# A graph attention kernel: loads, masks and q products in another order, score sums added by GpSimd, count stores all from the sync engine

**Profiler page.** One profiled execution on the slowest core, in us unless ns is written; L12 is line 12 of the kernel. 1 busy time (PEld: TensorE's weight loads), 2 busy tenths in 40 slices (PEclk: granted clock), 3 DMA queues, 4 the chain that ended last, 5 costly groups with the idle time before them and its releaser, 6 DMA issues.

```text
span 2877.2 us, 73967 instructions
## 1 busy us (share of the span) xinstructions
PE 2149.3 (75%) x15819; PEld 1747.0 (61%) x15819; DVE 2085.7 (72%) x6432; ACT 1032.3 (36%) x2105; POOL 1452.9 (50%) x1458
## 2 busy tenths in 40 slices
PE   1367877777777777777777887872449998989895
PEld 0257767677667676677676776771437777444443
DVE  4579999999999999999999777771677777121203
ACT  1035555555555555555555555540010000110101
POOL 5156666666666666666666677750028885000000
PEclk9579999999999999999999999995559999999997
DMA  3344444444444444444444444444127776333341
GB/s 65 49 102 114 110 115 113 115 112 114 115 115 113 115 111 115 115 115 112 115 114 115 116 113 114 114 106 74 35 77 225 223 224 208 134 146 139 142 179 35
DMA packets 395382, 344.06 MB, mean 120 GB/s; under 512 B 284796, under 2 KB 325184, under 8 KB 392639
## 3 DMA queue, kind: packets, MB, share of 16 engines
q1 hardware_dynamic: 258367, 231.90, 27.8%
q0 software_dynamic: 69056, 54.09, 8.2%
q10 hardware_dynamic: 67904, 57.34, 7.3%
HBM read 236.91 MB, written 105.21 MB: 119 GB/s over the span
## 4 chain that ended last, share of the span: by engine, by line
DVE 35%; PE 27%; issue 16%; DVEq 12%; SPq 4%; DMA 3%; ACT 1%; POOL 0%; ACTq 0%; POOLq 0%
PE bank L1034 11%; DVE bufR L1299 7%; DVE bufR L1300 7%; PE bank L926 6%; PE bank L917 5%; DVE bufR L1312 4%; DVE qk L1278 3%; DVEq L1469 3%; DVEq L1299 2%; DVE bufR L1307 2%; DMA bufP<-q_table 2%; DVE bufP L1466 2%; DVEq L1300 2%; DVE bufR L1270 1%; DVE part_alpha L1281 1%
## 5 line engine op out<-in xcount | busy, mean ns | idle before, releaser
L563 POOL DMA_INDIRECT xg<-in_x_dram,idx_slot x800 | 983.9, 1230 | 355.1 <-issue 286.8
L917 PE MATMUL bank<-bufR 125*125 125x250 bf16 x1424 | 240.4, 293 | 351.7 <-DVE bufR L1312 189.3
L1300 DVE TENSOR_SCALAR bufR<-iota_pair,mark_mem 125x250 bf16<-125x250 f16 x1424 | 482.8, 342 | 0.0
L1299 DVE TENSOR_SCALAR bufR<-iota_p,mark_mem 125x125 bf16<-125x125 bf16 x1424 | 461.6, 327 | 0.0
L907 PE MATMUL bank<-W2c,bufA 128*125 128x192 f32 x1600 | 423.9, 349 | 1.5 <-DVE bufP L1263 1.5
L917 PEld LDWEIGHTS bank<-bufR 125*125 125x125 bf16 x1424 | 155.6, 142 | 417.9 <-DVE bufR L1312 223.1
L605 POOL TENSOR_TENSOR bufA<-bufR,alpha_em 125x544 f32<-125x544 f32 x224 | 247.9, 1113 | 246.3 <-issue 217.6
L909 PE MATMUL bank<-Wlv,bufA 128*125 128x128 f32 x1600 | 369.9, 315 | 0.0
L908 PEld LDWEIGHTS bank<-Wlk,bufA 128*125 128x125 f32 x1600 | 304.6, 202 | 0.0
L907 PEld LDWEIGHTS bank<-W2c,bufA 128*125 128x125 f32 x1600 | 279.9, 206 | 35.9 <-issue 10.3
L926 PE MATMUL bank<-bufP,bufR 125*125 125x64 bf16 x2688 | 221.5, 238 | 100.7 <-DMA bufP<-q_table 52.2
(11 more groups left out here) (229 smaller groups left out, 3742.8 us busy)
## 6 DMA issues: line engine op xcount, KB each, us to landing
v_table<-bufP SPq DMA_DIRECT2D x200, 272.0 KB
bufR<-v_table SPq DMA_DIRECT2D x112, 272.0 KB, 3.0
bufR<-v_table ACTq DMA_DIRECT2D x112, 272.0 KB, 3.1
alpha_em<-adj SPq DMA_DIRECT2D x9, 3125.0 KB, 11.1
bufA<-adj SPq DMA_DIRECT2D x9, 3125.0 KB, 9.8
bufR<-local_dst SPq DMA_DIRECT2D x224, 125.0 KB, 3.2
adj<-bufR SPq DMA_DIRECT2D x358, 62.5 KB
adj<-bufR ACTq DMA_DIRECT2D x356, 62.5 KB
```

The source lines that it names most:

```text
L563: pool.indirect_dma_start(xg[:, q * G + j, :], None, x, bass.IndirectOffsetOnAxis(ap=idx_slot[:, q, j:j + 1], axis=0)).then_inc(s_x_rows[q ...
L917: mm = pe.matmul(bank[4][0:P, t * PW:(t + 1) * PW], lhsT=ohl[:, k, t, j, :], rhs=ohp[:, k, t, j, :], start=(j == 0), stop=(j == JA - 1))
L1299: dve.tensor_scalar(ohl[:, k, t, j, :], iota_p[0:P, :], loA[:, bass.ds(2 * m + t, 1), j], None, ALU.is_equal)
L1300: oh_pair = dve.tensor_scalar(ohp[:, k, t, j, :], iota_pair[0:P, :], pairA[:, bass.ds(2 * m + t, 1), j], None, ALU.is_equal)
```

**Starting point.**

| what | value |
|---|---|
| time, median of 3 runs | 2877.99 us (2872.33 to 2880.01) |
| the profiled execution | 2878.97 us, span 2877.2 us |
| busy: PE, DVE, ACT, POOL | 2149.3, 2085.7, 1032.3, 1452.9 us |
| DVE busy, 300 to 1200 us | 831.74 of 900 us |
| DVE busy, 1200 to 2000 us | 638.56 of 800 us |
| first transpose for the loop (L886) on the chain that ended last | 155.48 us |

**Reference program.**

```python
q = (x @ Wq).reshape(n, 8, 8)
rad = relu(edge_attr @ W1 + b1) @ W2                  # once for k, once for v
kv  = x[src] * (edge_sh @ Wang.T) @ Wlin * rad        # k: 64 wide, v: 128 wide
alpha = einsum('ehq,qk,ehk->eh', q[dst], Wdot, k)
ealpha = exp(alpha - segment_max(alpha, dst)[dst])
out = segment_sum(ealpha / denom[dst] * v, dst) @ Wout
x = layernorm(x + out)
for i in range(3):
    agg = segment_sum(x[src], dst)
    h = relu(relu((x + agg) @ W1[i] + b1[i]) @ W2[i] + b2[i])
    x = gamma[i] * (h - mean) * rsqrt(var + eps) + beta[i]
x = layernorm(x_after_attention + x)
```

**Modification.** In the prologue, the edge-source loads and the loads of the row ends of `dst` move: the first ones go to ACT's queue, the other source loads behind the walk on SP; the node weights are loaded after the loop; the mask work of DVE moves behind the q tables; the table transposes go two at a time and no longer wait for `W_st`; GpSimd no longer waits for the q table. In the loop, PE does `q_edges` before the second `count`; `add_scores` moves from DVE to the start of GpSimd's next slot, with two buffers of `part_alpha`; the stores of the counts that ACT issued are issued by SP. After the loop, `not_first` is loaded by SP.

```diff
-        part_alpha = sb("part_alpha", [P, G * H])
+        part_alpha = sb("part_alpha", [P, 2, G * H])
...
 # SP, prologue: dst_pair / dst_ends loads were ahead of the weights
-            sp.dma_start(rows_of[:, 0:2, :], src_v[:, 0:2, :]).then_inc(s_idx0, 16)
-            for a, b in IDX:
-                sp.dma_start(rows_of[:, a:b, :], src_v[:, a:b, :]).then_inc(s_idx, 16)
+            sp.wait_ge(s_dpair0, 1)
...
+                sp.dma_start(dst_pair[0:DF, 1:DE + 1], parts_of_rows).then_inc(s_dpair, 16)
...
             sp.wait_ge(s_steps, 1)
...
+            for a, b in IDX[1:]:
+                sp.dma_start(rows_of[:, a:b, :], src_v[:, a:b, :]).then_inc(s_idx, 16)
...
 # SP, slot
                 for m, k, seen in pairs:
-                    if k == 0:
-                        puts(m, k)
+                    puts(m, k)
                 next_row(i, q, g)
...
 # POOL
-            pool.wait_ge(s_qst, 16)
...
+            def add_scores(q, s):
+                c = pool.value_load(walkB[0:1, 0, bass.ds(s, 1)], min_val=0, max_val=NC - 1)
+                pool.wait_ge(s_reduced, s + 1)
+                if not isinstance(s, int) or s >= 1:
+                    pool.wait_ge(s_alpha, s)
+                o = alpha_em[:, bass.ds(c * (G * H), G * H)]
+                pool.tensor_tensor(o, o, part_alpha[:, q, :], ALU.add).then_inc(s_alpha, 1)
+
             def slot(q, g):
+                if not isinstance(g, int) or g >= 1:
+                    add_scores(1 - q, g - 1)
                 if within(g + 2):
                     part3(q, g + 2)
...
 # ACT, prologue
+            act.wait_ge(s_first_dst, 16)
+            act.dma_start(rows_of[:, 0:2, :], src_v[:, 0:2, :]).then_inc(s_idx0, 16)
+            act.dma_start(rows_of[:, IDX[0][0]:IDX[0][1], :], src_v[:, IDX[0][0]:IDX[0][1], :]).then_inc(s_idx, 16)
+            act.wait_ge(s_dpair0, 1)
...
+                for u in range(CUT):
+                    act.dma_start(dst_ends[u:DP - CUT:CUT, :], whole_rows[:, 0:CE:CE - 1]).then_inc(s_dpair, 16)
...
 # ACT, slot
-                for m, k, seen in pairs:
-                    if k == 1:
-                        puts(m, k)
...
 # PE, prologue
-            pe.wait_ge(s_wst, 16 * TERMS)
-            pe.wait_ge(s_identb, 1)
...
-                for k in range(SK[q == QB]):
+                for k in range(0, SK[q == QB], 2):
...
             pe.wait_ge(s_goal, 1)
+            pe.wait_ge(s_wst, 16 * TERMS)
+            pe.wait_ge(s_identb, 1)
...
 # PE, slot
-                for m, k, seen in pairs[1:]:
-                    count(m, k)
                 if within(g + 2):
                     pe.wait_ge(s_xTc, done(g + 2))
                 else:
                     pe.wait_ge(s_qk, g)
                 q_edges(i, q, g)
+                for m, k, seen in pairs[1:]:
+                    count(m, k)
...
 # DVE, scores
+                if not isinstance(s, int) or s >= 2:
+                    dve.wait_ge(s_alpha, s - 1)
+                dve.reduce_sum(part_alpha[:, k, :], qk[:, :, :].rearrange("p j (h k) -> p (j h) k", h=H), axis=AX_X).then_inc(s_reduced, 1)
...
 # DVE, slot
-                add_scores(g, c)
```

More of the change, by code:

```diff
@@ L313, in gnn @@
         block = ctx.enter_context(nc.Block())
+        src_v = src.rearrange("(g p j) -> p g j", p=P, j=G)
+        rows_of = idx_src.rearrange("p (g j) -> p g j", j=G)
         @block.sync
@@ L325, in _ @@
             sp.wait_ge(s_zero, 1)
[L326 to L335, removed]
             loads = [(Wq_sb[:, :], Wq), (Wlk[:, :], Wlin_k), (Wlv[:, :], Wlin_v),
@@ L343, in _ @@
                 sp.dma_start(a, b).then_inc(s_weights, 16)
-            src_v = src.rearrange("(g p j) -> p g j", p=P, j=G)
-            rows_of = idx_src.rearrange("p (g j) -> p g j", j=G)
-            sp.dma_start(rows_of[:, 0:2, :], src_v[:, 0:2, :]).then_inc(s_idx0, 16)
-            for a, b in IDX:
-                sp.dma_start(rows_of[:, a:b, :], src_v[:, a:b, :]).then_inc(s_idx, 16)
+            sp.wait_ge(s_dpair0, 1)
+            parts_of_rows = dst[0:DF * DE].rearrange("(p e) -> p e", e=DE)
+            whole_rows = dst[0:E // CE * CE].rearrange("(r e) -> r e", e=CE)
+            with nc.allow_non_contiguous_dma(reason="one value for each part of a row"):
+                sp.dma_start(dst_pair[0:DF, 1:DE + 1], parts_of_rows).then_inc(s_dpair, 16)
+                sp.dma_start(dst_pair[DF:DF + 1, 1:1 + E - DF * DE], dst[DF * DE:E].rearrange("(p e) -> p e", p=1)).then_inc(s_dpair, 16)
+                sp.dma_start(dst_pair[1:DF + 1, 0:1], parts_of_rows[:, DE - 1:DE]).then_inc(s_dpair, 16)
             sp.wait_ge(s_steps, 1)
@@ L484, in _ @@
             store(IT - 1, 1)
+            for m, k, seen in one_pair(IT - 1, 1):
+                puts(m, k)
             for k in range(2):
@@ L498, in _ @@
             load_q(SB - 1, 1)
+            sp.wait_ge(s_taken, NPAIR + 2)
+            sp.wait_ge(s_alpha, SB - 1)
+            for r in range(CH):
+                sp.dma_start(not_first[r * H:(r + 1) * H, :], pens[1, r * CE:(r + 1) * CE].partition_broadcast(H)).then_inc(s_not_first, 16)
+            sp.dma_start(Wout_sb[:, :], Wout).then_inc(s_node_weights, 16)
+            sp.dma_start(LW1[:, :, :], L_W1.rearrange("l a b -> a l b")).then_inc(s_node_weights, 16)
+            sp.dma_start(LW2[:, :, :], L_W2.rearrange("l a b -> a l b")).then_inc(s_node_weights, 16)
+            with nc.allow_non_contiguous_dma(reason="a column for each layer"):
+                for k, vec in enumerate((L_b1, L_b2, L_gamma, L_beta)):
+                    sp.dma_start(Lvec[:, k, :], vec.rearrange("l a -> a l")).then_inc(s_node_weights, 16)
             over = over_sp["reg"]
@@ L589, in _ @@
             rest1(0, 2)
-            with pool.Fori(0, IT - 2) as i:
+            for g in range(2):
+                slot(g, g)
+            with pool.Fori(1, IT - 2) as i:
                 for q in range(2):
                     slot(q, 2 * i + q)
-            for g in range(NC - 4, NC - 2):
+            for g in range(NC - 4, NC):
                 slot(g % 2, g)
+            add_scores(1, NC - 1)
+            with pool.Fori(IT, SB // 2) as i:
+                for q in range(2):
+                    add_scores(q, 2 * i + q)
             pool.sem_inc(s_weighted, NV)
@@ L613, in _ @@
                 act.sem_inc(s, 2)
+            act.wait_ge(s_first_dst, 16)
+            act.dma_start(rows_of[:, 0:2, :], src_v[:, 0:2, :]).then_inc(s_idx0, 16)
+            act.dma_start(rows_of[:, IDX[0][0]:IDX[0][1], :], src_v[:, IDX[0][0]:IDX[0][1], :]).then_inc(s_idx, 16)
+            act.wait_ge(s_dpair0, 1)
+            whole_rows = dst[0:E // CE * CE].rearrange("(r e) -> r e", e=CE)
+            with nc.allow_non_contiguous_dma(reason="one value for each part of a row"):
+                for u in range(CUT):
+                    act.dma_start(dst_ends[u:DP - CUT:CUT, :], whole_rows[:, 0:CE:CE - 1]).then_inc(s_dpair, 16)
+                act.dma_start(dst_ends[DP - CUT:DP, 0:1], dst[E // CE * CE:E // CE * CE + 1].partition_broadcast(CUT)).then_inc(s_dpair, 16)
             act.wait_ge(s_wangT, 1)
@@ L663, in _ @@
             act.sem_inc(s_narrowed, 2)
[L664 to L685, removed]
             def narrow(m, k, seen):
@@ L740, in _ @@
             act.wait_ge(s_taken, NPAIR + 2)
-            for tile, w, landed in ((not_last, 2, s_not_last), (not_first, 1, s_not_first)):
-                for r in range(CH):
-                    act.dma_start(tile[r * H:(r + 1) * H, :], pens[w, r * CE:(r + 1) * CE].partition_broadcast(H)).then_inc(landed, 16)
+            for r in range(CH):
+                act.wait_ge(s_alpha, NC + r + 1)
+                act.dma_start(not_last[r * H:(r + 1) * H, :], pens[2, r * CE:(r + 1) * CE].partition_broadcast(H)).then_inc(s_not_last, 16)
             for k in range(1, CG, 2):
@@ L861, in _ @@
                 pe.wait_ge(s_rowsF, 1 if q == QA else 2)
-                for k in range(SK[q == QB]):
+                for k in range(0, SK[q == QB], 2):
                     if n >= 2:
                         pe.wait_ge(s_tab, n - 1)
-                    for j in range(js):
-                        edges_j = slice(j * P, (j + 1) * P) if js == JA else slice(j, GE, G)
-                        mm = pe.transpose(bank[6 + n % 2][0:P, j * q:(j + 1) * q], tab[:, k, edges_j], ident[0:q, 0:q])
+                    for t in range(2):
+                        for j in range(js):
+                            edges_j = slice(j * P, (j + 1) * P) if js == JA else slice(j, GE, G)
+                            at = (t * js + j) * q
+                            mm = pe.transpose(bank[6 + n % 2][0:P, at:at + q], tab[:, k + t, edges_j], ident[0:q, 0:q])
                     mm.then_inc(s_tabT, 1)
@@ L1174, in _ @@
             dve.sem_inc(s_steps, 1)
[L1175 to L1181, removed]
             dve.wait_ge(s_degrees, 48)
@@ L1211, in _ @@
             dve.sem_inc(s_qnc, 1)
+            dve.wait_ge(s_dpair, 16 * (4 + CUT))
```

(28 more changed lines are left out.)

**After the run.** Slower: a run takes 2.0% more time than it did.

The kernel got slower: 2935.74 us (median of 4 runs, 2934.49 to 2938.16) against 2877.66 us for the kernel before on the same chip, a ratio of 1.0205 with a 95% interval of 1.0188 to 1.0223. The profiled execution took 2935.88 us, its span is 2934.1 us.

A forecast was written before the change was run, and what follows sets the result against it. The prediction took DVE to set the pace in the two-pair slots. It summed 2878 - 62 (two-pair slots) - 30 (prologue) - 6 (steps behind the loop) = 2780 us, 8 times in 10 between 2725 and 2845 us.

The forecast's parts named there:

- The step that failed: In the loop, SP gets two more stores a slot, which the forecast said should still fit; no time was counted.
- The named risk: GpSimd, tied to DVE's reduction, becomes the pace, all 200 slots 0.4 us longer: 2922 us; slower by over 0.3%: chance 0.08.
- The 0.6 to 0.8 us: In GpSimd's slot, the estimated addition with its register load; said to fit, making about 8.2 us.
- The gain in the two-pair slots: Loop: q products fill DVE's wait and the addition leaves DVE; 0.4 of 0.68 us in 156 slots, 62 us.
- The last 44 slots: One-pair slots of the loop: DVE has idle time and PE's order does not change; nothing counted.
- The prologue: Before the loop: source loads leave SP's path, transposes come off W_st, DVE's masks and tables then bind; 30 us gained.
- The 24 steps behind the loop: After the loop: the steps lose DVE's addition, about 0.25 us each; 6 us gained.

**Why the prediction was wrong.**

The forecast was 2780 us, 98 us faster; measured were 2935.74 us, 58 us slower than the 2877.66 us of the kernel before.

**The main cause.** The forecast had the sync engine with time to spare for the count stores moved to it. The sync engine's instruction stream became the pace of the 156 slots that count two pairs. Before, it waited 2.24 us in each slot of 9.09 us, so its own work was 6.85 us; two more count stores with their register loads and branch made that 9.85 us, and it waited no more. With the odd stores alone put back on ScalarE, the otherwise unchanged new kernel took 2742.65 us, 193 us less. With the stores left where they were and two other DMA issues taken off the sync engine, it took 2787.5 us (one run); the slot fell from 9.85 to 8.72 us, and the sync engine still waited for nothing. With all stores on the sync engine and nothing else changed, the kernel before went from 2875 to 2999 us (one run). Not the queue and not the landing of the stores was at fault: with the same stores in the same queue, ScalarE's wait for them fell from 3.1 to 0.86 us a slot once the sync engine had less to issue.

The Trainium skill, page "DMA: Bandwidth & Descriptors", section "Issuing engines are not separate DMA queues", says that issuing from several engines saves only the sequencer's time to start the DMA, usually small beside the DMA. The runs agree with the first half: it was the sequencer's time, register loads and branch with it, that made the slot long. What it has to be compared with here is the slot and not the DMA: 3.0 us for a pair of stores in a slot of 9.85 us.

**The step that failed** was the sentence that the sync engine's two more stores a slot "should still fit". It was not worked out. The rows were there: the list of the sync engine's waits in the kernel before gives 2.24 us of spare time a slot, and its timeline showed what a pair of stores costs. The issues themselves took 1.59 us from the first to the end of the second, and would have fitted; but from the end of the issue ahead of them to the issue behind them 3.59 us passed, about 3.1 us without the wait in it, since register loads and a branch belong to the pair. Three microseconds do not go into 2.24, and the slot became 9.85 us.

**The named risk came near in size by chance and had the wrong engine.** The forecast's slower case was that GpSimd, tied to DVE's reduction, would become the pace, at 2922 us. GpSimd's addition took 0.25 us behind 3.49 us of idle time, and with the addition put back on DVE the new kernel took 2946.83 us, no less. The wait row on GpSimd of 495 us over the run was a symptom of the slow slot. The 0.6 to 0.8 us that the forecast gave the addition with its register load stood on no row.

**The gain in the two-pair slots** was put at 62 us (0.4 us of each). With the sync engine relieved, a slot took 8.55 us, 0.54 less than before: 84 us. So the size was near, but its reason was half wrong. PE's new order was meant to remove DVE's wait for the q products. The forecast had put that wait at 0.45 us a slot, from rows over 300 to 2000 us that also hold the one-pair slots and the steps; in 200 to 1500 us it was 52.8 us in 143 slots, 0.37 us each. With the new order but without the addition on GpSimd and the moved stores, the slot took 9.03 us, hardly less than 9.09, since DVE's wait had moved to the second count (53.2 us in 144 slots). The gain came with the addition: against that kernel, DVE's busy time fell by 0.43 us a slot, of which 0.22 us is the addition itself and the rest mostly marks that got shorter.

**The last 44 slots**, which count one pair, were put at nothing, and they got 15.6 us shorter: from the 156th multiplication by q rows to the 200th score addition 352.0 us before and 336.4 after. With the addition back on DVE and the odd stores on ScalarE they took 364.2 us, so this gain, too, came with the addition on GpSimd.

**The prologue** was put at 30 us and gave 19.9: the loop's first transpose began at 135.57 us instead of 155.48. The sync engine left the path there, as forecast. But DVE's masks and tables were not all that then bound: GpSimd's gathers of table rows, which ended about 80 us and took until 92 us to land, stood on the path ahead of DVE's table work.

**The 24 steps behind the loop** were put at 6 us and gave 37.7 (106.5 to 68.8 us). The forecast counted DVE's addition and overlooked that q rows asked for while ScalarE's 32 mask loads were under way came late, two of them after 25.65 and 23.23 us. With the mask loads spread but the addition back on DVE the steps took 70.3 us, so the mask loads are nearly all of the gain and the addition some 1.5 us; with the mask loads as before and all count stores on the sync engine they took 109.7 us. The late rows were in the trace of before, at the place where the mask loads were moved from.

**What follows the steps** was not in the sum, and got 11.3 us longer, though no instruction there was changed except where loads are issued. The stretch from the first copy of the scores into the softmax's order (to `relaid`) to the end took 822 to 824 us in the four kernels with the addition on DVE (824.3 in the kernel before), and 836 us in the three with it on GpSimd (835.6 in the changed kernel). The difference lies in the weighted sum: from GpSimd's first product there to its last, 278.8 us before and 291.3 after. The busy times in that stretch are the same, 197.8 and 197.9 us of DVE, 246.8 and 246.7 of GpSimd; what grew is the share of DVE's own sequencer in the chain of waits, at the line that loads a block number into a register, from 28.6% to 33.6%. Why the same loads cost more is not shown: moving the addition changed DVE's program and GpSimd's at once.

**Without the moved stores** the forecast's range would have held: with the odd ones put back, 2742.65 us lies between 2725 and 2845 us. That is partly luck, since the steps gave six times what was counted, the prologue less, and the slots their gain for another reason.

**What to carry to other kernels.**

An engine that only issues DMAs has a budget too, and the profile's busy share doesn't show it: take its waits in one stretch, divide by the rounds, and compare the spare time with what a moved issue costs from one issue to the next, register loads and branches included, not with the length of the issue's record. Here the engine with an empty list of waits was the pace, and the long waits on the others were its echo. And a reordering that ends one wait pays only if what was put behind doesn't release the same engine a moment later.

**What the runs showed of the hardware.**

Marks of DVE that ran beside GpSimd's indirect DMAs were longer. Timeline of one slot of the kernel with only the stores put back (start, length):

```profile
1005.50 1.22 POOL L564 DMA_INDIRECT xg<-in_x_dram,idx_slot  x1 [0.42 <-issue]
...
1005.97 0.28 DVE L1323 TENSOR_SCALAR bufR<-iota_pair,mark_mem 125x250 bf16<-125x250 f16 x1
1006.16 0.56 DVE L1322 TENSOR_SCALAR bufR<-iota_p,mark_mem 125x125 bf16<-125x125 bf16 x1
...
1006.32 0.46 DVE L1323 TENSOR_SCALAR bufR<-iota_pair,mark_mem 125x250 bf16<-125x250 f16 x1
...
1006.70 0.24 DVE L1322 TENSOR_SCALAR bufR<-iota_p,mark_mem 125x125 bf16<-125x125 bf16 x1
```

About 0.7 us after a gather began, a pair of marks took 0.56 and 0.46 us; its neighbours took 0.24 to 0.28. This holds for the whole stretch: in slots 21 to 150 of this run, marks that began 0.6 to 1.0 us after the start of a gather took 364 to 570 ns on average, by tenths of a us, and all others 240 to 280 ns. There are 3.0 marks of over 400 ns a slot here, and 4.0 with the addition back on DVE; the mean mark is 312 ns against 355 and 336. With the addition at the start of GpSimd's slot, its gathers begin at a fixed place in DVE's slot; that this is why fewer marks meet them is argued, and that the gathers cause the long marks was not isolated by a run. The Trainium skill, page "SBUF — State Buffer", section "Who interferes with whom", says that DVE's `tensor_scalar` in a two-port mode and GpSimd share one pair of ports as an exclusive lock. Marks that get longer beside a gather are in line with that; no run here shows the lock itself, nor in which mode the marks ran.

The granted TensorE clock in 200 to 1500 us, as a share of the upper of its two levels (2.4 GHz; the other is 1.2), was 0.93 on average before, 0.86 in the changed kernel, and 0.97 with the odd stores put back. PE's busy time differs little, 1010.43, 1015.73 and 1033.04 us, for 8427, 7757 and 8959 matmuls: in the changed kernel PE did the least work in that time. The lower clock is not what made its slots long, since the sync engine, whose round set their length, waited for nothing, and PE has no share in the chain of waits listed for that stretch.
